# Moving the first batch's softmax maxima from the attention block into the query projection

## The chip, the cores and the metric

The program runs on one core of one Trainium2 chip. The metric is the device time of one execution in microseconds (us), lower is better. A core has TensorE (PE, matrix products into PSUM), VectorE (DVE), ScalarE (ACT), GpSimd (POOL) and SyncE (SP, which issues the DMA transfers); each runs its own list of instructions in order, and they wait for one another through semaphores.

## The reference

Four layers, each a cross attention and a feed-forward part, on `x` (16 batches x 56 rows x 256). The attention of layers 0, 1 and 3 is the same latent attention; layer 2 has a small self attention of another kind. All reductions of a row run over 1500 context positions.

```python
q_hk = (hidden_q @ Wq.T).reshape(Bv, Sv, H, K)
q_big = jnp.einsum('bshk,hkq->bshq', q_hk, w_kc_q) 
q_big = _apply_rope(q_big, sin_q[None, :, None, :], cos_q[None, :, None, :])
kv_r = _apply_rope(kv_c, sin_k[None], cos_k[None])          # 1500 x 64
q_r = jnp.einsum('bshq,hqr->bhsr', q_big, W_qr)
k_r = jnp.einsum('bld,hdr->bhlr', kv_r, W_kr)
scores = jnp.einsum('bhsr,bhlr->bhsl', q_r, k_r)
attn = jax.nn.softmax(scores, axis=-1)
ctx_c = jnp.einsum('bhsl,bld->bhsd', attn, kv_r)
...
return ctx @ Wo.T
```

In layer 0 the queries have no rope. The rotated context `kv_r` is the same in the three layers: the kernel makes it while layer 0 runs and stores it to memory, from which layers 1 and 3 load it.

## The kernel before, in words

The kernel folds the weights of each head (`W_kr`, `W_qr`, `w_kc_q`, `Wq`) so that a query of 64 elements meets the rotated context itself. A layer's latent attention is `latent_attention`: `project_queries`, then `attend`. Each is one block, in which all engines start together and which ends when all have ended.

`project_queries` goes over eight pairs of heads. In each, TensorE turns the next pair's weights (`turn_weights`), folds them (`fold_weights`, in layer 0 `fold_all` too) and makes this pair's queries for the 896 rows in two halves of 448. In layer 0 that is `direct`: three products for each half of the contraction, with a high and a low part in fp32r. In layers 1 and 3, the rope layers, it is `big` (u = 0 to 3, twelve products each), which VectorE multiplies by the tables (`rotate`, L629), GpSimd adds up (L691, L692), and `final` (L536) contracts. ScalarE copies the high part of each query half (`high`, L591), VectorE subtracts it for the low part (`low`, L635). A first pair, a hardware loop over six and a last pair (`over_pairs`). SyncE loads the weights two pairs ahead (`load`).

`attend` goes over 16 batches. For a batch, the 896 rows (16 heads x 56) stand as 7 tiles of 128. The greatest score of each row is found ahead of the scores: `maxima` (L863), three products of 500 columns a tile, and `maximum` (L1078), one reduction over 1500 columns. `max_row` (L875) turns the 7 x 128 negated maxima into one row, ScalarE's `row` (L993) copies it beside the queries, and `scores` (L895, L897) then make `score - max` in twelve tiles of 125 context positions, which ScalarE's `exponentials` (L1008) read, GpSimd adds up and `values` (L906) contracts. While batch b is worked on, the maxima of batch b + 1 are spread between its scores. For batch 0 nothing goes before: its maxima stand at the block's start,

```python
for j in range(NM):
    maxima(0, j)
...
maxima(1, 0)
max_row(0)
maxima(1, 1)
```

and in layer 0, where the keys do not yet exist, three groups of transposes of `rope_kv` (`Rotation.turn`, L159; ScalarE's `take_high`, L167; VectorE's `take_low`, L174) for batch 0 ahead of them and three for batch 1 among them. Keys for later batches are turned beside the scores. The out-projection (`output`, L834) stands in the same block, behind the last batch, and is not touched. PSUM has eight banks of 512 columns: in the rope projection two for the folded weights, one each for rT and wo, two for `big`, two for the queries `ps_q`.

## Time and profile before

| | us |
|---|---|
| median of 3 runs | 2501.13 (2500.45 to 2501.25) |
| the profiled execution, its own time | 2501.93 |
| its span in the profile | 2500.2 |
| TensorE busy | 2327.5 (93%) |
| VectorE / ScalarE / GpSimd busy | 1539.0 (62%) / 1074.9 (43%) / 1293.0 (52%) |
| maxima, L1078, 327 rows of VectorE | 561.6 |

Busy time says how long an engine worked, not whether anything waited for it. A row of the timeline gives the start in us from the span's start, the length, the engine, the line and operation with its output and inputs, how many instructions were merged, and in square brackets the idle time ahead of them with what ended it. The granted clock of TensorE is given as a share of full speed (1.00 is 2.4 GHz, 0.50 is 1.2 GHz). The profiled execution is 0.8 us above the median of the runs.

### The profile page before, as it was taken

The numbers are of one execution on the slowest core, as the hardware profiler recorded it, in microseconds if no ns is written. First come the engines' busy times: TensorE is split into PE (matmuls) and PEld (weight loads), VectorE is DVE, ScalarE is ACT, GpSimd is POOL, SyncE is SP. The second block draws the span as 40 slices with busy tenths as digits, with TensorE's granted clock in tenths as the row PEclk, the third lists the DMA queues.
The fourth block names the chain that finished last, engine by engine and source line by source line (L and its number), as shares of the span: only waits on it lengthen the run. The fifth ranks groups of instructions, "written<-read, shape, count | busy, mean of one in ns | idle before, by whom it ended". The sixth has DMA issues, their size and how long they took to land. (4 is left out here: it accounts for less than half of the span.)

```text
span 2500.2 us, 34853 instructions
## 1 busy us (share of the span) xinstructions
PE 2327.5 (93%) x11959; PEld 1669.6 (67%) x11959; DVE 1539.0 (62%) x1759; ACT 1074.9 (43%) x2118; POOL 1293.0 (52%) x746
## 2 busy tenths in 40 slices
PE   7899999996999989989999997987898999999978
PEld 5666666665899976656666665776664666666668
DVE  3478888865444447757676755453677676767524
ACT  3455565652444422234554551143221545545345
POOL 0067888771233325547777780012254677777523
PEclk8899999997999989979999997797898999999979
DMA  4222223211444431132323301004222223222033
GB/s 121 75 66 61 62 65 74 57 25 27 106 118 112 119 81 48 33 79 57 81 62 71 72 23 19 1 10 110 61 63 44 64 57 79 64 64 67 1 93 107
DMA packets 139330, 162.47 MB, mean 65 GB/s; under 512 B 68566, under 2 KB 111728, under 8 KB 139200
## 3 DMA queue, kind: packets, MB, share of 16 engines
q1 hardware_dynamic: 139200, 160.78, 25.7%
q8 instruction: 76, 1.25, 0.2%
q14 instruction: 54, 0.44, 0.1%
HBM read 130.06 MB, written 19.66 MB: 60 GB/s over the span
## 5 line engine op out<-in xcount | busy, mean ns | idle before, releaser
L1078 DVE TENSOR_REDUCE L_neg_max<-L_ps_max 128x1 fp32r<-128x1500 f32 x327 | 561.6, 1717 | 300.2 <-PE L_ps_max L863 298.1
L1163 POOL TENSOR_TENSOR L_total<-L_total,L_prob 125x896 f32<-125x896 f32 x288 | 622.2, 2160 | 41.4 <-POOL L_total L1163 0.5
L1008 ACT ACTIVATE L_prob<-L_ps_s 125x448 f32<-125x448 f32 x864 | 400.0, 561 | 313.4 <-PE L_ps_s L897 313.1
L895 PE MATMUL L_ps_s<-L_q,L_k_all 128*125 128x448 f32 x864 | 318.4, 369 | 0.0
L1163 POOL TENSOR_TENSOR L_total<-L_prob 125x896 f32<-125x896 f32 x48 | 109.4, 2280 | 284.6 <-ACT L_prob L1008 279.0
L863 PE MATMUL L_ps_max<-L_k_all,L_q 128*128 128x500 f32 x747 | 229.1, 416 | 12.2 <-DVE L_neg_max L1078 7.9
L897 PE MATMUL L_ps_s<-net_h_high,L_k_low 65*125 65x448 f32 x624 | 229.1, 367 | 0.0
L1163 POOL TENSOR_TENSOR L_total<-L_total,net_hT 125x896 f32<-125x896 f32 x96 | 209.4, 2181 | 13.1 <-POOL L_total L1163 0.5
L863 PEld LDWEIGHTS L_ps_max<-L_k_all,L_q 128*128 128x128 f32 x747 | 134.4, 194 | 106.8 <-issue 77.0
L1639 POOL TENSOR_TENSOR L0f_hid<-L0f_prod,L0f_gate 128x448 f32<-128x448 f32 x72 | 89.4, 1247 | 208.6 <-DVE L0f_prod L1611 208.6
L897 PE MATMUL L_ps_s<-net_h_high,net_h_low 65*125 65x448 f32 x528 | 196.0, 371 | 0.0
L1008 ACT ACTIVATE net_hT<-L_ps_s 125x448 f32<-125x448 f32 x288 | 136.6, 562 | 96.7 <-PE L_ps_s L897 96.7
L895 PEld LDWEIGHTS L_ps_s<-L_q,L_k_all 128*125 128x125 f32 x864 | 162.6, 188 | 20.5 <-issue 2.1
L1084 DVE RECIPROCAL L_tot<-L_tot 128x448 f32<-128x448 f32 x48 | 141.2, 2941 | 19.2 <-ACT L_tot L1015 19.2
L897 PEld LDWEIGHTS L_ps_s<-net_h_high,L_k_low 65*125 65x125 f32 x624 | 117.0, 187 | 13.1
L906 PE MATMUL L_ps_v<-L_prob,rope_kv 125*64 125x448 f32 x576 | 118.8, 547 | 0.0
L1531 PE MATMUL L0f_ps_h<-net_h_high,L0f_high 128*128 128x448 f32 x288 | 106.3, 369 | 4.2 <-DVE L0f_low L1602 4.2
L897 PEld LDWEIGHTS L_ps_s<-net_h_high,net_h_low 65*125 65x125 f32 x528 | 100.8, 191 | 11.6
L1531 PE MATMUL L0f_ps_h<-net_h_low,L0f_high 128*128 128x448 f32 x288 | 106.3, 369 | 0.0
L906 PE MATMUL L_ps_v<-L_prob,L_kv 125*64 125x448 f32 x512 | 106.1, 545 | 0.0
L1531 PE MATMUL L0f_ps_h<-net_h_high,L0f_low 128*128 128x448 f32 x288 | 106.0, 368 | 0.0
L629 DVE TENSOR_TENSOR L1p_prod<-L1p_ps_big,L1p_tab 96x448 f32<-96x448 f32 x128 | 72.9, 615 | 40.5 <-PE L1p_ps_big L524 39.0
(417 smaller groups left out, 4731.8 us busy)
## 6 DMA issues: line engine op xcount, KB each, us to landing
L0f_gate<-gates SPq DMA_DIRECT2D x72, 224.0 KB
L_k_all<-kv_high SPq DMA_DIRECT2D x40, 375.0 KB, 7.3
net_h_high<-L_q SPq DMA_DIRECT2D x48, 224.0 KB, 2.8
L3f_gate<-gates SPq DMA_DIRECT2D x16, 448.0 KB, 4.1
net_cT<-in_L_xattn_Wq SPq DMA_DIRECT2D x24, 256.0 KB, 2.8
net_cT<-in_L_xattn_Wo SPq DMA_DIRECT2D x48, 128.0 KB, 2.3
rope_raw<-in_ctx SPq DMA_DIRECT2D x16, 375.0 KB
kv_rows<-rope_kv SPq DMA_DIRECT2D x16, 375.0 KB
```

What stands on the lines that cost most here:

```text
L629: last = nc.vector.tensor_tensor(prod[:, u % 2, n, :], ps_big[0:AQ, z, 0:CH], tab[:, table, :], ALU.mult)
L863: last = nc.tensor.matmul((ps_s if apart else ps_max)[:, c, 0:MC], net.q[:, b, j * P:(j + 1) * P], k_all[b % 3][:, c * MC:(c + 1) * MC], s ...
L895: nc.tensor.matmul(ps_s[0:KP, (n - 1) % 4, 0:CH], k_all[b % 3][:, t * KP:(t + 1) * KP], net.q[:, b, c * CH:(c + 1) * CH], start=True, stop ...
L897: nc.tensor.matmul(ps_s[0:KP, (n - 1) % 4, 0:CH], k_low[b % NL][:, t * KP:(t + 1) * KP], q_max[b % 2][:, c * CH:(c + 1) * CH], start=False ...
L906: last = nc.tensor.matmul(ps_v[c * DC:(c + 1) * DC, 0:CH], kv[b % NV][:, t, :], prob[(TL * b + t) % NP][:, c * CH:(c + 1) * CH], start=(t ...
L1008: nc.scalar.activation(prob[(TL * b + t) % NP][:, c * CH:(c + 1) * CH], ps_s[0:KP, (halves(b, t, c) - 1) % 4, 0:CH], ACT.Exp).then_inc(exp ...
L1078: nc.vector.tensor_reduce(neg_max[b % 2][:, j:j + 1], three, AX.XY, ALU.max, negate=True).then_inc(max_done, 1)
L1084: nc.vector.reciprocal(tot[:], tot[:]).then_inc(inv_done, 1)
L1163: nc.gpsimd.tensor_tensor(total[b % 2][:], prob[TL * b % NP] if t == 1 else total[b % 2][:], prob[(TL * b + t) % NP], ALU.add).then_inc(po ...
L1531: last = nc.tensor.matmul(ps_h[:, NU * c + n, 0:CH], w1_of(w)[:, u, n, k, :], h[:, k, c * CH:(c + 1) * CH], start=(k == 0 and j == 0), sto ...
L1639: nc.gpsimd.tensor_tensor(hid[:, c], prod[:, c] if up else act_out[:, c], gate[:, u, c * CH:(c + 1) * CH], ALU.mult).then_inc(hid_done, 1)
```

## The change

- `FirstBatch` exists in all three layers and owns batch 0's and batch 1's keys, their low part (both in layer 0, batch 0's in the rope layers), the queries and values of batch 0 in the rope layers, and the maxima.
- Heads stand in `net.q` in the order in which they are made (pair i fills columns 112 i to 112 i + 111), so that a tile of 128 rows is complete after its last pair; `net.m`, the folded output weights, is laid out to match, with two half-height copies instead of one.
- From pair 2 on, `part(i - 2, c)` makes one product of 500 columns at three places of each pair and VectorE reduces each by itself (`maximum`); the tile's maximum of its three parts is taken at the end (`negate`). After the last pair's `big` (layer 0: `direct`) come tile 6, the first tile of batch 1 and the row.
- In layer 0, batch 0's keys are turned in pair 1 and batch 1's in pairs 2, 3 and 4, one group each (`next_turn`), all through the bank `ps_m` that the parts use.
- The rope layers have one bank for `ps_q` instead of two. In their last pair VectorE's `low(i, 0)` stands ahead of the last `rotate`.
- The loads of `FirstBatch` are issued at the projection's start, the queries' for batch 0 in two pieces near its end. In `attend` SyncE starts with batch 1 in the rope layers. In layer 0 it still starts with `load_max(0)`.
- The hardware loop over pairs is written out. `attend` starts with `maxima(1, 1)`, and ScalarE with a one-element exponential.

```diff
+        keys(0)
+        sp.dma_start(self.low[0][0:DC].bitcast(F32), self.net.kv_low[0]).then_inc(self.rest_in, 16)
+        sp.dma_start(self.values[:], self.net.kv_rows[0]).then_inc(self.rest_in, 16)
+        keys(1)
+
+    def load_queries(self, sp, columns):
+        sp.dma_start(self.q_max[0:DC, columns].bitcast(F32), self.net.q[0:DC, 0, columns].bitcast(F32)).then_inc(self.max_in, 16)
+
+    def fill_ones(self, pool):
...
+        j, c = n // 3, n % 3
+        self.nc.tensor.matmul(bank[:, 0:MC], self.net.q[:, 0, j * P:(j + 1) * P], self.keys[0][:, c * MC:(c + 1) * MC],
+                              start=True, stop=True).then_inc(self.part_mm, 1)
+
+    def maximum(self, dve, n, bank):
+        dve.wait_ge(self.part_mm, n + 1)
+        self.nc.vector.tensor_reduce(self.part[:, n // 3, n % 3:n % 3 + 1], bank[:, 0:MC], AX.X, ALU.max).then_inc(self.part_done, 1)
+
+    def negate(self, dve):
+        dve.wait_ge(self.part_done, 3 * TT)
+        self.nc.vector.tensor_reduce(self.neg_max[0][:], self.part[:], AX.X, ALU.max, negate=True).then_inc(self.neg_done, 1)
+
+    def next_products(self, pe, banks):
...
         ps_rT, ps_wo = ps("ps_rT", [P, 512]), ps("ps_wo", [P, 512])
-        ps_b = ps("ps_b", [P, 2, 512])
-        ps_a = None if rope else ps("ps_a", [P, 512])
+        ps_three = ps("ps_three", [P, 3, 512])
+        ps_b, ps_a, ps_m = ps_three[:, 0:2], ps_three[:, 2], ps_three[:, 2]
...
                 act.wait_ge(m_mm, i + 1)
-                nc.scalar.activation(net.m[:, i, :], ps_wo[:, 0:D], ACT.Copy).then_inc(m_out, 1)
+                half = slice(i // 4 * DC, (i // 4 + 1) * DC)
+                for a in (0, 1):
+                    last = nc.scalar.activation(net.m[half, 2 * (i % 4) + a, :], ps_wo[a * DC:(a + 1) * DC, 0:D], ACT.Copy)
+                last.then_inc(m_out, 1)
...
-        ps_q = ps("ps_q", [P, 2, 512])
+        NQB = 1 if rope else 2
+        ps_q = ps("ps_q", [P, NQB, 512])
         if rope:
             ps_big = ps("ps_big", [P, 2, 512])
+            ps_row = ps_big
+        else:
+            ps_m = ps("ps_m", [P, 512])[:]
+            ps_row = ps_three
+        part_banks = [ps_m] * (3 * TT - 3) + [ps_rT[:], ps_wo[:], ps_rT[:]]
         block = ctx.enter_context(nc.Block())
 
-        def over_pairs(eng, project):
-
-            project(0, 0, 1, first=True)
-            with eng.Fori(0, HP // 2 - 1) as it:
-                project(2 * it + 1, 1, it + 2)
-                project(2 * it + 2, 0, it + 2)
-            project(HP - 1, 1, None)
+        def over_pairs(project):
+
+            for i in range(HP):
+                project(i, i % 2, (i + 1) // 2 + 1 if i + 1 < HP else None, first=(i == 0))
...
-            if first_batch:
+            else:
                 first_batch.load(sp)
+            for i in range(HP - 2):
+
+                sp.wait_ge(b_mm, i + 3)
+                load(sp, i + 2, i % 2)
             if rotation:
                 rotation.load(sp, 2)
+            else:
+                for pair, columns in ((5, slice(0, first_batch.LOADED)), (HP - 1, slice(first_batch.LOADED, NQ))):
+                    sp.wait_ge(high_done, 2 * pair + 1)
+                    first_batch.load_queries(sp, columns)
 
...
-                pe.wait_ge(low_done, 2 * i + c + 1)
+                pe.wait_ge(low_done, 2 * i + c + 3 - NQB)
...
+            def part(j, c):
+
+                if rotation and j == -1:
+                    if c:
+                        pe.wait_ge(rotation.low_done, c)
+                    rotation.turn(pe, 0, c, ps_m)
+                if j < 0:
+                    return
+                n = 3 * j + c
+                if rotation and c == 0:
+                    pe.wait_ge(rotation.low_done, 3 + min(j, 3))
+                elif n == 0:
+                    pe.wait_ge(first_batch.keys_in[0], 32)
+                if c == 0:
+                    pe.wait_ge(low_done, 2 * first_batch.last_pair(j) + 3)
+                if j < TT - 1 and n:
+                    pe.wait_ge(first_batch.part_done, n)
+                first_batch.product(pe, n, part_banks[n])
+
+            def next_turn(i):
+
+                if i in (2, 3, 4):
+                    pe.wait_ge(first_batch.part_done, 3 * (i - 1))
+                    rotation.turn(pe, 1, i - 2, ps_m)
+
+            def last_parts():
+
+                pe.wait_ge(m_out, HP + 1)
+                part(TT - 1, 0)
+                part(TT - 1, 1)
+                if not rotation:
+                    pe.wait_ge(first_batch.keys_in[1], 32)
+                pe.wait_ge(first_batch.part_done, 3 * (TT - 1))
+                first_batch.next_products(pe, ps_three)
+                pe.wait_ge(first_batch.part_done, 3 * TT - 2)
+                part(TT - 1, 2)
...
+                    part(i - 2, 0)
                     big(i, par, 1)
                     if more:
                         fold_weights(pe, i + 1, 1 - par)
+                    part(i - 2, 1)
                     big(i, par, 2)
                     final(i, par, 0)
+                    part(i - 2, 2)
                     big(i, par, 3)
                     if not more:
+                        last_parts()
                         final(i, par, 1)
+                        first_batch.row(pe, ps_row)
                 else:
                     if more:
                         turn_weights(pe, i + 1, 1 - par, nth)
                     direct(i, par, 0)
+                    part(i - 2, 0)
                     if more:
                         fold_weights(pe, i + 1, 1 - par)
                     direct(i, par, 1)
+                    part(i - 2, 1)
                     if more:
                         fold_all(pe, i + 1, 1 - par)
+                    part(i - 2, 2)
+                    next_turn(i)
+                    if not more:
+                        last_parts()
+                        pe.wait_ge(first_batch.next_done, 1)
+                        first_batch.row(pe, ps_row)
...
-            return net.q[rows, c * BC:(c + 1) * BC, bass.ds((i + HP * a) * S, S)]
+            return net.q[rows, c * BC:(c + 1) * BC, (2 * i + a) * S:(2 * i + a + 1) * S]
...
+                        first_batch.take_row(act, ps_row)
                 else:
                     if more:
                         act_prep(act, i + 1, 1 - par, 0)
                     high(i, 0)
+                    if i == 1:
+                        rotation.take_high(act, 0, 0, ps_m, first_batch.keys[0])
                     if more:
                         for n in (1, 2, 3):
                             act_prep(act, i + 1, 1 - par, n)
                     high(i, 1)
+                    if i == 1:
+                        rotation.take_high(act, 0, 1, ps_m, first_batch.keys[0])
                     if more:
                         act_prep(act, i + 1, 1 - par, 4)
-
-            over_pairs(act, project)
+                    if i == 1:
+                        rotation.take_high(act, 0, 2, ps_m, first_batch.keys[0])
+                    if i in (2, 3, 4):
+                        rotation.take_high(act, 1, i - 2, ps_m, first_batch.keys[1])
+                    if not more:
+                        first_batch.take_row(act, ps_row)
...
+            def part(j, c):
+                if rotation and j == -1:
+                    rotation.take_low(dve, 0, c, ps_m, first_batch.keys[0], first_batch.low[0])
+                if j >= 0:
+                    first_batch.maximum(dve, 3 * j + c, part_banks[3 * j + c])
+
+            def last_parts():
+                for c in range(3):
+                    part(TT - 1, c)
+                first_batch.negate(dve)
+                first_batch.next_maximum(dve, ps_three)
...
                         dve_prep(dve, i + 1, 1 - par, 0)
+                    part(i - 2, 0)
                     rotate(i, 1)
                     if not first:
                         low(i - 1, 1)
+                    part(i - 2, 1)
                     rotate(i, 2)
                     if more:
                         dve_prep(dve, i + 1, 1 - par, 2)
-                    rotate(i, 3)
-                    low(i, 0)
-                    if not more:
+                        part(i - 2, 2)
+                        rotate(i, 3)
+                        low(i, 0)
+                    else:
+                        low(i, 0)
+                        part(i - 2, 2)
+                        rotate(i, 3)
+                        last_parts()
                         low(i, 1)
                 else:
                     if more:
@@ -659,24 +811,33 @@
                     if first:
                         rotation.multiply_cos(dve, 0)
                         rotation.add_rows(dve, 0)
-                    low(i, 0)
-                    low(i, 1)
+                    for c in (0, 1):
+                        if i > 1:
+                            part(i - 2, c)
+                        low(i, c)
+                        if i == 1:
+                            part(i - 2, c)
                     if more:
                         dve_prep(dve, i + 1, 1 - par, 2)
                     if first:
                         rotation.multiply_cos(dve, 1)
                         rotation.add_rows(dve, 1)
+                    part(i - 2, 2)
+                    if i in (2, 3, 4):
+                        rotation.take_low(dve, 1, i - 2, ps_m, first_batch.keys[1], first_batch.low[1])
                     if not more:
+                        last_parts()
                         rotation.multiply_cos(dve, 2)
...
-            load_low(0)
-            load_max(0)
-            load_keys(1)
...
-            if rotation:
-                for g in range(3):
-                    rotation.turn(pe, 0, g, first_bank(0, g))
-            for j in range(NM):
-                maxima(0, j)
-            if rotation:
-                pe.wait_ge(max_done, NM - 1)
-                for g in range(3):
-                    rotation.turn(pe, 1, g, first_bank(1, g))
-            maxima(1, 0)
-            max_row(0)
             maxima(1, 1)
-            pe.wait_ge(ones_set, NL)
...
-            if rotation:
-                for b in (0, 1):
-                    for g in range(3):
-                        rotation.take_high(act, b, g, first_bank(b, g), k_all[b])
-            row(0)
+            nc.scalar.activation(raw[1][0:1, 0:1], net.eps[0:1, 0:1], ACT.Exp)
```

VectorE in a middle pair of layer 1's projection. `L1p_prod` is the output of `rotate`, `L_q` of `low`, `L1first_part` of the new reductions (in `L1p_ps_three` lies their bank). Before, second pair of the loop's body:

```order
L629 TENSOR_TENSOR L1p_prod<-L1p_ps_big,L1p_tab 96x448 x2
L450 REGISTER_ALU
L451 COPY L1p_rT<-L1p_ps_rT 64x512
L625 REGISTER_ALU
L627 ISA
L629 TENSOR_TENSOR L1p_prod<-L1p_ps_big,L1p_tab 96x448 x2
L627 REGISTER_ALU
L629 TENSOR_TENSOR L1p_prod<-L1p_ps_big,L1p_tab 96x448 x2
L633 REGISTER_ALU
L635 ISA
L635 TENSOR_TENSOR L_q<-L1p_ps_q,L_q 64x8x56
```

After:

```order
L762 TENSOR_TENSOR L1p_prod<-L1p_ps_big,L1p_tab 96x448 x4
L518 COPY L1p_rT<-L1p_ps_rT 64x512
L228 TENSOR_REDUCE L1first_part<-L1p_ps_three 128x1
L762 TENSOR_TENSOR L1p_prod<-L1p_ps_big,L1p_tab 96x448 x4
L768 TENSOR_TENSOR L_q<-L1p_ps_q,L_q 64x8x56 x2
L228 TENSOR_REDUCE L1first_part<-L1p_ps_three 128x1
L762 TENSOR_TENSOR L1p_prod<-L1p_ps_big,L1p_tab 96x448 x4
L521 TENSOR_TENSOR L1p_b_low<-L1p_ps_three,L1p_b_high 128x768
L228 TENSOR_REDUCE L1first_part<-L1p_ps_three 128x1
L762 TENSOR_TENSOR L1p_prod<-L1p_ps_big,L1p_tab 96x448 x4
L768 TENSOR_TENSOR L_q<-L1p_ps_q,L_q 64x8x56 x2
```

The three reductions stand behind the copy of rT, behind the query subtraction and behind b_low, each ahead of a rotation; the register instructions of the loop are gone.

VectorE at the end of layer 1's projection. Before:

```order
L629 TENSOR_TENSOR L1p_prod<-L1p_ps_big,L1p_tab 96x448 x8
L635 TENSOR_TENSOR L_q<-L1p_ps_q,L_q 64x8x56 x4
L325 UNCONDITIONAL_BRANCH
L1050 UNCONDITIONAL_BRANCH
L1078 TENSOR_REDUCE L_neg_max<-L_ps_max 128x1
```

After:

```order
L762 TENSOR_TENSOR L1p_prod<-L1p_ps_big,L1p_tab 96x448 x4
L768 TENSOR_TENSOR L_q<-L1p_ps_q,L_q 64x8x56 x2
L228 TENSOR_REDUCE L1first_part<-L1p_ps_three 128x1
L762 TENSOR_TENSOR L1p_prod<-L1p_ps_big,L1p_tab 96x448 x4
L228 TENSOR_REDUCE L1first_part<-L1p_ps_rT 128x1
L228 TENSOR_REDUCE L1first_part<-L1p_ps_wo 128x1
L228 TENSOR_REDUCE L1first_part<-L1p_ps_rT 128x1
L232 TENSOR_REDUCE L1first_neg_max<-L1first_part 128x7
L242 TENSOR_REDUCE L1first_neg_max<-L1p_ps_three 128x1
L768 TENSOR_TENSOR L_q<-L1p_ps_q,L_q 64x8x56 x2
```

The first query half's subtraction and one reduction now stand between the last two rotations; five more reductions stand between the last rotation and the last subtraction.

TensorE in layer 0, end of pair 2 and start of pair 3 (`L0p_ps_q` are the queries, the row with x8 is `fold_all`, the rows after it the turning of pair 4's weights). Before:

```order
L546 MATMUL L0p_ps_q<-net_h_high,L0p_a_low 128x448
L414 REGISTER_ALU
L420 MATMUL L0p_ps_a<-L0p_c_sb,L0p_bt_sb 128x64 x8
L371 MATMUL L0p_ps_wo<-net_ident,net_cT 128x128 x4
L378 MATMUL L0p_ps_rT<-net_ident,net_cT 64x96 x4
```

After:

```order
L618 MATMUL L0p_ps_q<-net_h_high,L0p_a_low 128x448
L223 MATMUL L0p_ps_m<-L0first_keys,L_q 128x500
L484 MATMUL L0p_ps_three<-L0p_c_sb,L0p_bt_sb 128x64 x8
L223 MATMUL L0p_ps_m<-L0first_keys,L_q 128x500
L159 MATMUL L0p_ps_m<-net_ident,rope_kv 64x125 x4
L435 MATMUL L0p_ps_wo<-net_ident,net_cT 128x128 x4
L442 MATMUL L0p_ps_rT<-net_ident,net_cT 64x96 x4
```

A part's product stands ahead of `fold_all`, another behind it, and the turn of a group of batch 1's keys, in the same bank `L0p_ps_m`, ahead of the next pair's weights.

## Rows read from the trace of the kernel before

**Rows 1.** The page: its first line, and TensorE's share of the span.

```profile
span 2500.2 us, 34853 instructions
PE 2327.5 (93%) x11959; PEld 1669.6 (67%) x11959; DVE 1539.0 (62%) x1759; ACT 1074.9 (43%) x2118; POOL 1293.0 (52%) x746
```

**Rows 2.** Stages: stretch, length, PE, PEld, DVE, ACT, POOL busy, PEclk, DMA, GB/s.

```profile
41.10:53.10 12.00, 12.00 (x58) 9.01 (x59) 3.67 (x6) 4.54 (x8) 0.00 (x0) 0.72 0.26 74
53.10:62.40 9.30, 8.96 (x61) 7.08 (x61) 3.55 (x7) 4.84 (x9) 0.00 (x0) 1.00 0.38 100
...
100.70:103.90 3.20, 3.12 (x8) 2.81 (x9) 0.02 (x1) 0.48 (x1) 0.00 (x0) 0.50 0.00 0
...
109.20:134.70 25.50, 19.22 (x58) 12.19 (x59) 17.51 (x14) 9.15 (x14) 3.90 (x3) 0.57 0.48 105
921.00:1070.90 149.90, 141.14 (x722) 91.73 (x723) 103.18 (x174) 32.52 (x60) 72.06 (x65) 0.96 0.16 45
1070.90:1089.50 18.60, 14.67 (x34) 8.76 (x35) 13.48 (x8) 2.19 (x2) 2.60 (x2) 0.50 0.82 168
...
1923.30:1941.90 18.60, 14.68 (x35) 8.74 (x36) 13.48 (x8) 2.19 (x2) 2.56 (x2) 0.50 0.81 169
```

**Rows 3.** Timeline of TensorE, opening of layer 0: first product and first score.

```profile
109.22 2.68 PE L159 MATMUL L_ps_s<-net_ident,rope_kv 125*64 125x125 f32 x12 [4.29 <-PEq L325]
...
134.72 0.58 PE L895 MATMUL L_ps_s<-L_q,L_k_all 128*125 128x448 f32 x1
```

**Rows 4.** Costliest groups (page), then timeline rows of VectorE and TensorE in layer 0.

```profile
L1078 DVE TENSOR_REDUCE L_neg_max<-L_ps_max 128x1 fp32r<-128x1500 f32 x327 | 561.6, 1717 | 300.2 <-PE L_ps_max L863 298.1
...
128.09 0.67 DVE L174 TENSOR_TENSOR L_k_low<-L_ps_s,L_k_all 64x500 fp32r<-64x500 f32 x1 [0.53 <-ACT L_k_all L167]
...
138.71 0.84 PE L863 MATMUL L_ps_max<-L_k_all,L_q 128*128 128x500 f32 x3
```

**Rows 5.** Timeline of VectorE in one pair of layer 1's projection.

```profile
1034.23 2.36 DVE L629 TENSOR_TENSOR L1p_prod<-L1p_ps_big,L1p_tab 96x448 f32<-96x448 f32 x4 [1.46 <-PE L1p_ps_big L524]
...
1039.54 2.36 DVE L629 TENSOR_TENSOR L1p_prod<-L1p_ps_big,L1p_tab 96x448 f32<-96x448 f32 x4 [1.67 <-PE L1p_ps_big L524]
...
1043.80 2.39 DVE L629 TENSOR_TENSOR L1p_prod<-L1p_ps_big,L1p_tab 96x448 f32<-96x448 f32 x4 [1.03 <-PE L1p_ps_big L524]
```

**Rows 6.** Timeline, last pair of layer 1's projection: ScalarE, VectorE, TensorE, VectorE.

```profile
1058.23 1.10 ACT L591 ACTIVATE L_q<-L1p_ps_q 64x448 fp32r<-64x448 f32 x2 [6.79 <-PE L1p_ps_q L536]
...
1059.69 2.33 DVE L629 TENSOR_TENSOR L1p_prod<-L1p_ps_big,L1p_tab 96x448 f32<-96x448 f32 x4 [2.08 <-PE L1p_ps_big L524]
...
1064.36 3.25 PE L536 MATMUL L1p_ps_q<-L1p_y,L1p_c_sb 96*64 96x448 f32 x8 [3.53 <-POOL L1p_y L692]
...
1068.78 1.26 DVE L635 TENSOR_TENSOR L_q<-L1p_ps_q,L_q 64x448 fp32r<-64x448 f32 x2 [5.48 <-ACT L_q L591]
```

**Rows 7.** Timeline rows of layer 0; DMA view of two openings.

```profile
27.41 1.00 POOL L124 TENSOR_TENSOR rope_turned<-rope_raw,rope_sin 125x384 f32<-125x384 f32 x1
...
110.46 2.63 POOL L1155 MEMSET L_k_low<- 1x1500 f32 x2
...
29.40 0.94 DVE L130 TENSOR_TENSOR rope_raw<-rope_raw,rope_cos 125x768 f32<-125x768 f32 x1
...
63.29 0.43 DVE L458 TENSOR_TENSOR L0p_a_low<-L0p_ps_a,L0p_a_high 128x256 fp32r<-128x256 f32 x1
...
41.08 0.65 PE L371 MATMUL L0p_ps_wo<-net_ident,net_cT 128*128 128x128 f32 x4 [1.29 <-DMA net_cT<-in_L_xattn_Wo]
...
100.78 0.74 PE L546 MATMUL L0p_ps_q<-net_h_high,L0p_a_high 128*128 128x448 f32 x1 [1.25 <-DVE L0p_a_low L458]
...
143.91 0.59 PE L159 MATMUL L_ps_s<-net_ident,rope_kv 125*64 125x125 f32 x4 [1.21 <-DVE rope_kv L137]
...
net_h_high<-L_q SPq DMA_DIRECT2D x2, 224.0 KB, 5.4
...
DMA packets 771, 3.16 MB, mean 144 GB/s; under 512 B 133, under 2 KB 133, under 8 KB 770
```

150 lines of the change are left out of this document (84 added, 66 removed).

## Prediction

> **What bounds the kernel now.** The page first: TensorE is busy 93% of a 2500.2 us span [rows 1], so I looked for stretches where it is not, by the table of stages. Three stretches stand out, the openings of the latent attention in layers 0, 1 and 3: 25.5, 18.6 and 18.6 us at a granted clock of 0.57, 0.50 and 0.50 [rows 2], half of full speed, where a warm pair of the projection shows 1.00. The timeline of TensorE shows what they hold: from the first turned keys (layer 0, 109.22) or the first maxima (layers 1 and 3) to the first score product (134.72 in layer 0) [rows 3]. What they are paced by is VectorE: seven maxima of 1.72 us each over 128x1500 of PSUM [rows 4], one behind the other, and no other work beside them. In layer 0 two rounds of turned keys come on top. The projection ahead of each is another picture: in the rope layers TensorE is nearly full, while VectorE stands idle three times a pair, 1.46, 1.67 and 1.03 us, each time until a rope product is ready [rows 5]. The change moves work from the first place into the second.
>
> **The openings, removed.** In all three layers the first batch's maxima, the first of the second batch's, their row and ScalarE's copy of it leave the block. What stays ahead of the first score is one tile's three products, 1.4 us at half clock. Layers 1 and 3: 18.6 - 1.4 = **17.2 us** gained each. Their keys, low keys, values and queries are loaded within the projection, so no transfer stands ahead of the score. Layer 0 still loads the queries for the score product (`load_max(0)`) at the block's start; such a load took 5.4 us from issue to landing there, beside the key stores [rows 7], and it was covered before. It is now what comes last: 25.5 - 5.4 = **20.1 us**.
>
> **Rope layers, the added products.** From pair 2 on every pair has three products of 500 columns (0.84 us for three, warm, [rows 4], so 0.25 each) and three maxima of 500 columns. No row has a 500-column maximum: a third of the long one is 0.57, a 64x500 subtraction from PSUM 0.67 us [rows 4]. I take 0.65, near the second, which has the same length and source. VectorE: 2.0 us a pair into 4.2 us of idle. Where: the first maximum stands after the copy of rT, before a 1.46 us wait; the second after the query subtraction, before 1.67; the third after b_low, before 1.03. Each product comes at the point at which TensorE goes on to the next rope product, whose first half takes 1.2 us; 0.25 + 0.65 fits. So VectorE's share is hidden; without that cover it would cost 2.0 us a pair. TensorE's is not: 5 pairs x 0.75 = **+3.75 us** a layer. The query bank is one instead of two: a final product now waits for the subtraction of the half before it. Between the two, TensorE has a whole rope product (12 matmuls; VectorE takes 2.4 us for its rotation [rows 5], and the two keep step) and the next pair's weight turns (about 1.1 us), 3.5 us in all; VectorE finishes the rotation in 1.2 of them and subtracts in 1.26 [rows 6]. I cost it at nothing, with 1 us to spare. The second copy that fills `net.m` (0.4 us) lies in ScalarE's idle time.
>
> **Rope layers, the last pair.** VectorE now subtracts the first query half before the last rotation. ScalarE's copy of it ends at 1058.23 + 1.10 = 1059.33 [rows 6]; 1.26 us of subtraction and 0.65 of maximum put the last rotation at 1061.3 instead of 1059.69, +1.6, and the products and the maximum ahead of it add some 0.4: **+2.0 us**. Behind it the old chain stands: GpSimd's sums, the final product that starts at 1064.36, the copy, the subtraction from 1068.78 [rows 6]. The three last maxima, the maximum over their parts (0.2) and the 1.72 us maximum of the second batch, 4 us in all, lie beside it (it takes 6.8 us after the rotation's end). The row (0.95 us) and its copy (0.91) run on TensorE and ScalarE beside the last subtraction. Layers 1 and 3 each: 17.2 - 3.75 - 2.0 = **11.4 us** faster.
>
> **Layer 0.** (a) Two memsets of 1.3 us [rows 7] go ahead of GpSimd's sine products, whose end at 27.41 + 1.00 was 1.0 us before VectorE's cosine product at 29.40 [rows 7]. So that product comes 2.6 - 1.0 = 1.6 us later, and with it the context load and the weights of pair 2 behind it in SyncE's queue; TensorE waited for these weights already (41.08, 1.29 us, [rows 7]): **+1.6**. (b) Pair 1 turns the first keys in three groups (0.6 us warm [rows 7], 0.8 cold) with one wait for the bank: **+2.6**. (c) Pairs 2 to 4: three products 0.75, then a turn of the second keys. This turn uses the same bank, so it waits for the third maximum, which stands behind a_low on VectorE: a_low ends at 63.29 + 0.43, the maximum at 64.4, while TensorE, which goes on to the next pair at 62.4, would be free at 62.65. A stall of 1.8 us, and the turn 0.5: 3.0 x 3 = **+9.0**. What is queued behind the turn is the next pair's weight turning, so nothing covers it. (d) Pairs 5, 6: **+1.5**. (e) From the last pair's first product to the block's start it was 109.22 - 100.78 = 8.4 us. Now VectorE has, after the first query half is out (2.2 + 1.1 + 0.3 us), two subtractions, five short maxima, the maximum over parts, the long maximum and the cosine product (1.0): 2.5 + 3.25 + 0.2 + 1.7 + 1.0; then, beside the last of these, row and copy (1.9), with waits between engines 15.4 us: **+7.0**. Sum: 1.6 + 2.6 + 9.0 + 1.5 + 7.0 - 20.1 = **+1.6 us**, slower.
>
> **The clock in layer 0.** Idle gaps of 1.25 and 1.29 us [rows 7] were each followed by half clock (0.50 from 100.7 on, and the pair from 41.1 at a mean of 0.72, [rows 2]); after one of 1.21 (143.91, [rows 7]) the score products went on at full clock. That pair took 12.0 us its neighbour 9.3 at 1.00: 2.7 us. After three stalls of 1.8 us the price is between 0 and 3 x 3.4 = 10 (a pair with 7 us at half clock loses up to 3.4). I take 5, the middle, as the rows point both ways. Layer 0: **+6.6**.
>
> **Sum.** -11.4 - 11.4 + 6.6 = -16.2 us, from the profiled execution's 2501.93 us: 2485.7. The median of the runs is 0.8 lower, so 2484.9. A measurement of this kernel tells about 0.2% (5 us) from no change.
>
> **Two rules of the Trainium skill.** The loop over pairs is written out. In this trace the warm pairs of layer 0 show no idle time at the loop's back edge: one of them takes 9.3 us, 8.96 of it TensorE busy [rows 2]; so I give unrolling nothing. The Trainium skill, "Runtime: NRT & Kernel Launch", Instruction fetch mechanics, says that a taken branch whose target is out of the current fetch window stalls until it is fetched; by that rule there would be a gain, which is a rival below. Cutting a maximum in three costs VectorE's fixed part twice more, by my rows 3 x 0.65 - 1.72 = 0.2 us a tile. The Trainium skill, "VectorE: DVE Perf Modes", The TRN2 errata, gives PSUM sources 120 cycles plus one an element at 0.96 GHz; an estimate by that page is 0.65 us for 500 elements and 1.69 for 1500; with 1.72 traced, it agrees here.
>
> **Rivals.**
> 1. The clock holds in layer 0. For it: the 1.21 us gap. Then 2485 - 5 = 2480.
> 2. It falls after all three stalls, at 3.4 us. For it: both gaps within this stage. 2490.
> 3. The first batches' loads, six of 375 KB, stand ahead of pair 2's weights on SyncE. In layer 1's opening 3.16 MB, the same amount as these loads and the weights together, took some 19 us [rows 7]; from the projection's start at 921 [rows 2] that is 940, and the weights are wanted after a pair (149.9 / 8 = 18.7 us) and a rope product (2.4): 942. If they come 3 us late in both layers: 2491. Against it: 2 us of margin by the row.
> 4. Loop entry and exit cost what the two gaps of rows 7 show (1.29 and 1.25 us, and some 3.9 us lost at half clock behind them), and writing the pairs out removes that: 2485 - 6.4 = 2479. Against it: both gaps name a load and a_low, not the sequencer. The branch rule above would be its mechanism.
> 5. The other side: in the rope layers the rhythm of TensorE and VectorE breaks. A maximum that misses its slot delays the rope products behind it on VectorE, and the one query bank makes the final product wait. With all three maxima and one subtraction exposed it is 3 x 0.65 + 1.26 = 3.2 us a pair, over 6 pairs and 2 layers 38 us: 2523. It decides from 16.2 / 12 = 1.35 us a pair. For it: VectorE, busy 103.2 of 149.9 us in layer 1's projection [rows 2], 12.9 of 18.7 a pair, would be at 14.9 of 19.4. Against it: each slot is 0.1 to 0.7 us longer than its maximum and product.
> 6. The change does not do what it says, a transfer holding the first score anyway. In layer 0 that is in the sum; in the rope layers all four loads have most of a projection of 150 us.
>
> **How the numbers follow.** Forecast 0.38, rival 1 0.22, 2 0.14, 3 0.10, 4 0.04, 5 0.11, 6 0.01. The likeliest is 2485. The range from 2473 to 2496 takes in rivals 1 to 4 with some error in the stages' sums (the maxima at 0.57 or 0.67 move the total by under 1 us, the chain (e) by 2) and leaves out rival 5. Faster by over 0.2% (below 2496): all but rivals 5 and 6 and a tail of 3: 0.87. Within 0.2%: 0.04, part of rival 5. Slower: 0.09.
>
> **What would show it.** Right: layers 1 and 3 begin scores some 1.4 us after the block's start; a pair from 2 on takes 0.75 us more than before; the maxima of 500 columns take 0.65 us and TensorE has no new idle time on a rope product; in layer 0 pairs 2 to 4 take over 12 us, with 1.8 us idle ahead of the turn of keys, and the first score waits for a DMA of queries. Wrong: idle time of TensorE on VectorE in the rope pairs beyond 1.3 us each, a pair 2 that waits for its weights there, or first scores that come over 6 us after the block's start.

## The result, and the profile after

The changed kernel takes 2479.93 us (median of 4 runs, 2478.59 to 2485.35) beside 2500.79 of the kernel before (4 runs) on the same chip: ratio of the means 0.9921, 95% interval 0.9904 to 0.9938. Forecast were 2485 and a range from 2473 to 2496. The direction and the size came out; how the sum is split over the layers came out only in part, and that is what the experiments are about.

The page's first lines, which answer to [rows 1]:

```profile
span 2478.4 us, 33993 instructions
PE 2310.3 (93%) x11959; PEld 1663.5 (67%) x11959; DVE 1541.4 (62%) x1804; ACT 1085.4 (44%) x2145; POOL 1292.9 (52%) x746
```

TensorE has the same 11959 products, and its share is still 93%; the mean granted clock rose from 0.941 to 0.950. The table of stages of the changed kernel, in the columns of [rows 2]: layer 0's pairs 1 to 5 (five rows), its last pair from the first query product to the block's start, its opening, its first scores; then layer 1's projection and opening, and the first scores of layer 3:

```profile
42.92:55.67 12.75, 11.74 (x71) 9.49 (x71) 5.94 (x10) 7.51 (x14) 0.00 (x0) 0.87 0.35 97
55.67:66.94 11.27, 9.99 (x67) 8.04 (x66) 6.13 (x10) 6.45 (x12) 0.00 (x0) 1.00 0.31 86
66.94:78.38 11.44, 10.17 (x67) 8.18 (x66) 6.13 (x10) 6.46 (x12) 0.00 (x0) 0.99 0.30 84
78.38:91.05 12.67, 11.39 (x67) 9.14 (x66) 6.18 (x10) 6.45 (x12) 0.00 (x0) 0.88 0.25 68
91.05:100.45 9.40, 9.40 (x64) 7.68 (x63) 4.79 (x8) 6.16 (x12) 1.98 (x2) 1.00 0.17 55
110.69:123.52 12.83, 5.83 (x28) 4.11 (x29) 9.57 (x14) 3.09 (x6) 0.04 (x1) 0.96 0.00 0
123.52:126.88 3.36, 1.60 (x4) 0.81 (x4) 1.72 (x1) 1.46 (x2) 1.31 (x1) 0.50 0.60 116
126.88:132.70 5.82, 5.82 (x15) 5.07 (x16) 0.00 (x0) 3.26 (x6) 1.75 (x1) 0.50 0.71 160
916.71:1071.90 155.19, 146.94 (x753) 96.53 (x754) 118.57 (x197) 36.05 (x69) 72.83 (x66) 0.96 0.22 53
1071.90:1073.29 1.39, 1.39 (x3) 1.13 (x4) 0.00 (x0) 1.38 (x2) 1.31 (x1) 0.50 0.25 58
...
1916.63:1922.00 5.37, 5.37 (x16) 4.66 (x15) 1.72 (x1) 3.34 (x7) 1.45 (x1) 0.50 0.94 213
```

The openings fell from 25.5 and 18.6 us to 3.36 and 1.39. Layer 1's projection grew by 5.3 us and layer 0's pairs 2 to 4 by 7.6. The last row shows something the prediction had no term for: the first scores still begin at half clock (0.50), as they did before.

The timeline of TensorE in the changed kernel has the waits: layer 0's pair 1 on its weights, the turn of a group of batch 1's keys, the first score; then the end of layer 1's projection and the block's first product:

```profile
42.92 0.66 PE L435 MATMUL L0p_ps_wo<-net_ident,net_cT 128*128 128x128 f32 x4 [2.02 <-DMA net_cT<-in_L_xattn_Wo]
...
77.78 0.81 PE L159 MATMUL L0p_ps_m<-net_ident,rope_kv 125*64 125x125 f32 x4 [1.27 <-DVE L0first_part L228]
...
126.88 0.74 PE L1048 MATMUL L_ps_s<-L_q,L0first_keys 128*125 128x448 f32 x1 [1.76 <-DMA net_h_high<-L_q]
...
1063.64 0.50 PE L223 MATMUL L1p_ps_rT<-L1first_keys,L_q 128*128 128x500 f32 x1 [1.69 <-DVE L1first_part L228]
1065.35 3.26 PE L608 MATMUL L1p_ps_q<-L1p_y,L1p_c_sb 96*64 96x448 f32 x8 [1.21 <-POOL L1p_y L853]
...
1071.90 1.59 PE L1010 MATMUL L_ps_max<-L1first_keys,L_q 128*128 128x500 f32 x3 [2.47 <-PEq L389]
```

VectorE in one pair of layer 1's projection, against [rows 5]:

```profile
976.58 0.68 DVE L228 TENSOR_REDUCE L1first_part<-L1p_ps_three 128x1 f32<-128x500 f32 x1 [0.64 <-PE L1p_ps_three L223]
977.87 2.31 DVE L762 TENSOR_TENSOR L1p_prod<-L1p_ps_big,L1p_tab 96x448 f32<-96x448 f32 x4 [0.61 <-POOL L1p_y L853]
...
982.15 0.68 DVE L228 TENSOR_REDUCE L1first_part<-L1p_ps_three 128x1 f32<-128x500 f32 x1 [0.68 <-PE L1p_ps_three L223]
983.44 2.29 DVE L762 TENSOR_TENSOR L1p_prod<-L1p_ps_big,L1p_tab 96x448 f32<-96x448 f32 x4 [0.61 <-PE L1p_ps_big L596]
...
986.66 0.68 DVE L228 TENSOR_REDUCE L1first_part<-L1p_ps_three 128x1 f32<-128x500 f32 x1
987.94 2.29 DVE L762 TENSOR_TENSOR L1p_prod<-L1p_ps_big,L1p_tab 96x448 f32<-96x448 f32 x4 [0.60 <-PE L1p_ps_big L596]
```

A maximum of 500 columns takes 0.68 us, and what is left of each of the three waits is 0.60 to 0.68 us.

**The two traces side by side.** The place to compare is the end of each layer's first batch (the products of its totals). There the changed kernel leads by 5.4 us in layer 0 (164.96 against 170.38), 15.9 in layer 1 (1107.05, 1122.97) and 22.4 in layer 3 (1951.82, 1974.22). At the first score it leads by 7.8 (126.88 against 134.72), 16.2 (1073.29, 1089.52) and 25.3 us (1916.63, 1941.88). So in this pair of traces each first batch gives some of it back: 2.4, 0.3 and 2.9 us. One pair of traces can't tell what of that is the change. The first batches of layers 1 and 3, TensorE busy all through, with the mean granted clock as the first of the last three numbers: layers 1 and 3 before, layer 3 of the kernel before with its loops written out, layers 1 and 3 as changed:

```profile
1089.52:1122.97 33.45, 33.45 (x155) 23.45 (x153) 17.48 (x11) 18.25 (x38) 22.70 (x11) 0.94 0.23 54
1941.88:1974.22 32.34, 32.34 (x156) 22.52 (x154) 17.58 (x11) 17.93 (x38) 22.68 (x11) 0.97 0.23 55
...
1937.57:1972.64 35.07, 35.07 (x155) 24.76 (x153) 17.48 (x11) 18.46 (x38) 22.62 (x11) 0.89 0.21 52
...
1073.29:1107.05 33.76, 33.76 (x156) 23.66 (x154) 17.48 (x11) 18.32 (x39) 22.67 (x11) 0.93 0.43 103
1916.63:1951.82 35.19, 35.19 (x155) 24.82 (x154) 17.49 (x11) 18.58 (x39) 22.67 (x11) 0.89 0.42 99
```

The length follows the clock alone, and 35.1 us at 0.89 also occurs with the old opening of 18.6 us.

### The profile page after: what moved, and what is told of

Same layout as the page of the kernel before. It is cut to its first block and busy times, and to the rows that moved or that the text cites. A ratio compares the mean times of both kernels' runs of the same rounds, so it can differ in the third digit from the quotient of the medians.

```text
span 2478.4 us, 33993 instructions
## 1 busy us (share of the span) xinstructions
PE 2310.3 (93%) x11959; PEld 1663.5 (67%) x11959; DVE 1541.4 (62%) x1804; ACT 1085.4 (44%) x2145; POOL 1292.9 (52%) x746
## 5 line engine op out<-in xcount | busy, mean ns | idle before, releaser
L1214 DVE TENSOR_REDUCE L3first_neg_max<-L_ps_max 128x1 fp32r<-128x1500 f32 x104 | 179.0, 1721 | 121.7 <-PE L_ps_max L1010 120.8
L1214 DVE TENSOR_REDUCE L1first_neg_max<-L_ps_max 128x1 fp32r<-128x1500 f32 x104 | 179.0, 1721 | 119.8 <-PE L_ps_max L1010 118.9
L1214 DVE TENSOR_REDUCE L0first_neg_max<-L_ps_max 128x1 fp32r<-128x1500 f32 x104 | 177.8, 1710 | 60.4 <-PE L_ps_max L1010 60.1
L1050 PE MATMUL L_ps_s<-net_h_high,net_h_low 65*125 65x448 f32 x504 | 185.2, 368 | 0.0
L1221 DVE RECIPROCAL L_tot<-L_tot 128x448 f32<-128x448 f32 x48 | 141.2, 2941 | 19.1 <-ACT L_tot L1156 19.1
L1048 PE MATMUL L_ps_s<-L_q,L_k_all 128*125 128x448 f32 x360 | 132.3, 367 | 0.0
L1050 PEld LDWEIGHTS L_ps_s<-net_h_high,net_h_low 65*125 65x125 f32 x504 | 94.4, 187 | 11.0
L1048 PE MATMUL L_ps_s<-L_q,L0first_keys 128*125 128x448 f32 x264 | 98.8, 374 | 1.8 <-DMA net_h_high<-L_q 1.8
L1048 PE MATMUL L_ps_s<-L_q,L3first_keys 128*125 128x448 f32 x264 | 99.2, 376 | 0.0
L1048 PE MATMUL L_ps_s<-L_q,L1first_keys 128*125 128x448 f32 x264 | 98.5, 373 | 0.0
L1050 PE MATMUL L_ps_s<-net_h_high,L0first_low 65*125 65x448 f32 x264 | 98.1, 372 | 0.0
```

Source lines behind the costliest of these rows:

```text
L1048: nc.tensor.matmul(ps_s[0:KP, (n - 1) % 4, 0:CH], k_all[b % 3][:, t * KP:(t + 1) * KP], net.q[:, b, c * CH:(c + 1) * CH], start=True, stop ...
L1050: nc.tensor.matmul(ps_s[0:KP, (n - 1) % 4, 0:CH], k_low[b % NL][:, t * KP:(t + 1) * KP], q_max[b % 2][:, c * CH:(c + 1) * CH], start=False ...
L1214: nc.vector.tensor_reduce(neg_max[b % 2][:, j:j + 1], ps_max[:, :, 0:MC], AX.XY, ALU.max, negate=True).then_inc(max_done, 1)
L1221: nc.vector.reciprocal(tot[:], tot[:]).then_inc(inv_done, 1)
```

## The experiments

Three tables first; the kernels in them are told one by one below. They are made from the timeline of TensorE of each profiled execution, one execution a row. "Pair" is from one turning of weights (the copy of Wo into `ps_wo`) to the next; "end" from the turning of the last pair's weights, which stands in the pair before, to the block's first product; "opening" on to the first score; "batch" on to the first batch's totals.

Layers 1 and 3, us (layer 1 / layer 3):

| kernel | pair | end | opening | batch |
|---|---|---|---|---|
| before | 17.6 | 40.9 / 39.5 | 18.6 / 18.6 | 33.5 / 32.3 |
| loops written out | 17.7 | 40.8 / 39.7 | 18.6 / 18.6 | 33.3 / 35.1 |
| changed | 18.4 | 43.4 / 43.3 | 1.4 / 1.4 | 33.8 / 35.2 |
| changed, once more | 18.4 | 43.3 / 43.3 | 1.4 / 1.4 | 32.5 / 33.8 |
| layer 0 as before | 18.4 | 43.3 / 43.3 | 1.4 / 1.4 | 32.5 / 32.5 |
| third maximum early (layer 0 only) | 18.4 | 43.3 / 43.3 | 1.4 / 1.4 | 33.6 / 33.8 |
| four edits (layer 0 only) | 18.4 | 43.3 / 43.3 | 1.4 / 1.4 | 33.9 / 32.5 |
| every short maximum twice | 18.4 | 44.0 / 44.0 | 1.4 / 1.4 | 35.2 / 33.4 |
| 8 unread products | 18.4 | 44.7 / 44.6 | 0.75 / 0.75 | 31.6 / 31.6 |
| 18 unread products | 18.4 | 41.8 / 41.8 | 0.76 / 0.76 | 31.6 / 31.6 |

The last column, which ends at the first batch's totals, is the one to use with care. With the old opening (four first batches) its mean is 33.5 us, with the new one in kernels that don't touch these layers (ten) 33.4: in layers 1 and 3 the change takes nothing back there. What differs is the execution.

Layer 0, us ("pair 0" from its start to pair 1's; "sum" to the totals of the first batch):

| kernel | pair 0 | pair 1 | pairs 2-4 | pair 5 | end | opening | batch | sum |
|---|---|---|---|---|---|---|---|---|
| before | 14.4 | 12.0 | 27.8 | 9.3 | 19.1 | 25.5 | 35.7 | 143.7 |
| the same code, in the hybrid | 13.7 | 9.3 | 27.8 | 9.3 | 19.1 | 25.5 | 35.7 | 140.3 |
| loops written out | 13.7 | 9.6 | 26.8 | 8.9 | 17.2 | 25.5 | 35.7 | 137.3 |
| changed | 15.4 | 12.8 | 35.4 | 9.4 | 23.1 | 3.4 | 38.1 | 137.5 |
| changed, once more | 15.6 | 12.7 | 35.3 | 10.9 | 24.3 | 3.3 | 38.1 | 140.2 |
| third maximum early | 15.7 | 12.7 | 30.5 | 9.7 | 26.6 | 3.3 | 37.6 | 136.2 |
| four edits | 14.0 | 11.2 | 30.5 | 9.6 | 21.9 | 1.4 | 38.9 | 127.5 |
| both (four edits, 18 unread products in layers 1 and 3) | 14.2 | 11.2 | 30.5 | 9.6 | 21.9 | 1.4 | 40.8 | 129.5 |
| all, and unread products | 13.8 | 11.5 | 30.5 | 9.6 | 21.9 | 0.8 | 42.8 | 130.8 |

Three more kernels have layer 0 as changed (every short maximum twice, 8 and 18 unread products): their sums are 140.3, 137.3 and 137.8, their batches 38.1, 37.6 and 38.1. Here the batch did grow by the change: 35.7 us in all three traces of the old opening, 37.6 to 38.1 in the five of the changed layer 0.

Times of whole kernels, and the ratio (of the means) to the kernel before on the same chip:

| kernel | median us | kernel before | ratio, 95% interval |
|---|---|---|---|
| changed | 2479.9 | 2500.8 | 0.9921 (0.9904 to 0.9938) |
| loops written out | 2500.2 | 2503.3 | 0.9987 (0.9976 to 0.9999) |
| layer 0 as before | 2483.3 | 2503.3 | 0.9918 (0.9893 to 0.9943) |
| third maximum early | 2477.6 | 2503.3 | 0.9896 (0.9871 to 0.9921) |
| every short maximum twice | 2484.8 | 2503.3 | 0.9918 (0.9892 to 0.9944) |
| changed, once more | 2483.1 | 2505.5 | 0.9907 (0.9892 to 0.9922) |
| 18 unread products | 2474.5 | 2505.5 | 0.9879 (0.9864 to 0.9894) |
| four edits in layer 0 | 2468.0 | 2505.5 | 0.9844 (0.9831 to 0.9858) |
| both | 2464.4 | 2505.5 | 0.9836 (0.9823 to 0.9850) |
| all, and unread products in layer 0 | 2466.6 | 2503.4 | 0.9851 (0.9835 to 0.9866) |
| 8 unread products | 2481.5 | 2503.4 | 0.9916 (0.9901 to 0.9931) |

### The loops written out, nothing else

```
 # the kernel before
-            project(0, 0, 1, first=True)
-            with eng.Fori(0, HP // 2 - 1) as it:
-                project(2 * it + 1, 1, it + 2)
-                project(2 * it + 2, 0, it + 2)
-            project(HP - 1, 1, None)
+            for i in range(HP):
+                project(i, i % 2, (i + 1) // 2 + 1 if i + 1 < HP else None, first=(i == 0))
...
-            with sp.Fori(0, HP // 2 - 1) as it:
...
+            for i in range(HP - 2):
```

> The kernel before, with its loops over the head pairs written out on every engine and nothing else changed. Theory of the prediction (unrolling is worth nothing): 2500.8 us, within 1 us of the kernel before, and the two gaps of 1.29 and 1.25 us at the loop's entry and exit in layer 0 stay, since a load and a_low cause them. Rival 4 (the entry and the exit cost these gaps and the half clock behind them): 6 us less, 2494, and both gaps shrink. If unrolled code is slower to start, the projection's first product in layer 0 comes some 0.8 us later than 26.68, as it does in the changed kernel (27.50).

Measured: 2500.16 us, ratio 0.9987 with 1 outside the interval by a hair. The whole kernel hardly tells, but the stages do: layer 0's warm pairs take 8.94 us instead of 9.26, and pairs of layers 1 and 3 17.66 instead of 17.57. As for the start, the second pair's weights were turned at 27.68, where the kernel before has 26.68, the next kernel, whose layer 0 has the loops, 27.14, and the changed one 27.50. The trace of the kernel before had it, in rows that I had not read. VectorE and TensorE in layer 0, kernel before:

```profile
89.77 1.26 DVE L635 TENSOR_TENSOR L_q<-L0p_ps_q,L_q 64x448 f32 x2 [3.26 <-ACT L_q L591]
91.06 0.42 DVE L458 TENSOR_TENSOR L0p_a_low<-L0p_ps_a,L0p_a_high 128x256 fp32r<-128x256 f32 x1
...
82.37 0.47 PE L546 MATMUL L0p_ps_q<-net_h_high,L0p_a_high 128*128 128x448 f32 x1 [0.33 <-DVE L0p_a_low L458]
```

With the loops written out the same two rows of VectorE, and the wait ahead of the last pair:

```profile
86.11 1.26 DVE L629 TENSOR_TENSOR L_q<-L0p_ps_q,L_q 64x448 fp32r<-64x448 f32 x2 [3.26 <-ACT L_q L585]
87.40 0.42 DVE L458 TENSOR_TENSOR L0p_a_low<-L0p_ps_a,L0p_a_high 128x256 fp32r<-128x256 f32 x1
...
96.80 0.47 PE L540 MATMUL L0p_ps_q<-net_h_high,L0p_a_high 128*128 128x448 f32 x1 [1.00 <-DVE L0p_a_low L458]
```

ScalarE's copy ahead of this subtraction runs from 88.51 in the kernel before (1.09 us, so to 89.60) and from 84.99 here (to 86.08): the subtraction follows 0.17 us behind it in the loop, 0.03 behind it written out. In the last pair of the kernel before, which stands behind the loop, it follows 0.04 us behind (a copy from 103.42 of 1.09 us, the subtraction at 104.55). So it goes with the loop's body; that a register stands in its waits and addresses fits, and wasn't tested apart. A chain of such hand-overs leads to a_low, for which TensorE waits 0.33 us a pair in the loop and not at all written out. The wait ahead of the last pair shrinks from 1.25 to 1.00 us, and the clock behind it stays at full speed (the last pair's end takes 17.2 instead of 19.1 us). Rival 4 had the sign and half of the place. Its first gap is the weights' and comes and goes (0.26 us here, 0.51 in the next kernel, which has the loop); its second gave 1.9 us, clock included, and the pairs between, where it expected nothing, 1.3. Layer 0 gains 3.0 us (140.3 to 137.3) that way, and layers 1 and 3 lose some 0.5 each.

### Layer 0 as before, layers 1 and 3 as changed

```
+                if not rope:
+                    project_queries_old(net, tag, rope, weights[tag], rotation, None)
+                    attend_old(net, tag, split, following, rotation, None)
+                    return
```

> Layers 1 and 3 as changed, layer 0 as it was before. This splits the gain. By the traces before and after, layer 0 keeps 4.4 us of the gain, layer 1 11 and layer 3 7: then this kernel takes 2479.9 + 4.4 = 2484 us. By the prediction's terms (layer 0 loses 6.6 us, layers 1 and 3 gain 11.4 each) it would be 2478, faster than the whole change.

Measured: 2483.27 us, where 2484 and 2478 stood against each other. The ratio, 0.9918, lies between the changed kernel's two (0.9921, 0.9907). So nearly the whole gain is in layers 1 and 3. The sign of layer 0's part isn't settled by these totals, whose intervals are 4 to 6 us to either side; the stages settle it: up to the totals of layer 0's first batch the two traces of the code before take 143.7 and 140.3 us, the five of the changed code 137.3 to 140.3 (mean 138.6). That is a gain of 3.4 us between the means, or 2.8 if one counts that the changed code starts some 0.6 us later, and not a loss of 6.6. The trace adds a warning: layer 0 is here the code before, and its first batch ends 3.4 us sooner than in the first trace of that code (140.3 against 143.7), all of it in pairs 0 and 1, where TensorE's wait for weights is 0.51 us instead of 1.29 and the clock stays full. The [rows 2] pair at a clock of 0.72 was one execution's.

### The third short maximum ahead of the second query subtraction

```
 # the changed kernel, layer 0, pairs 2 to 7
 TensorE
-                        fold_all(pe, i + 1, 1 - par)
-                    part(i - 2, 2)
+                        fold_all(pe, i + 1, 1 - par, lambda: part(i - 2, 2))   # between its two halves
 VectorE
                             part(i - 2, c)
+                            if c:
+                                part(i - 2, 2)
                         low(i, c)
...
-                    part(i - 2, 2)                                  # behind a_low
```

> The changed kernel, with layer 0's third short product in the middle of the fold's products and its maximum ahead of the second query subtraction and of a_low. Theory (the turn of the second keys waits 1.28 us three times for the third maximum, because that stands behind the subtraction and a_low, and the clock falls once behind it): the three stalls shrink to under 0.3 us, pairs 2 to 4 take 10.0 us each at full clock, the last pair loses some of its 1.53 us wait; 3.0 + 1.2 + 0.5 = some 4.7 us less than 2479.9, 2475. Rival (the wait only moves, because a_low now comes later and the next pair's query products wait for it): pairs 2 to 4 stay at 11.3 us or more, 2479 to 2481.

Measured: 2477.61 us; the ratio is 0.9896 beside 0.9907 and 0.9921 of the changed kernel, no difference that the intervals can tell. The stages, pairs 2 and 3 (pair 4 takes the 10.23 us of pair 3) and the last pair's first products:

```profile
57.44:67.46 10.02, 10.02 (x68) 8.20 (x67) 5.03 (x8) 6.42 (x12) 0.00 (x0) 1.00 0.28 76
67.46:77.69 10.23, 10.10 (x67) 8.21 (x66) 6.22 (x11) 6.45 (x13) 0.00 (x0) 1.00 0.34 90
...
109.68:113.80 4.12, 4.12 (x12) 3.65 (x13) 1.58 (x3) 1.08 (x2) 0.00 (x0) 0.59 0.00 0
```

Pairs 2 to 4 do what the theory says: 4.9 us less, at full clock. Pairs 5 to 7 do what the rival says: with no turn of keys beside them, a_low is what TensorE waits for, 0.68 us and, ahead of the last pair, 1.68 (that wait was 0.69 in the changed kernel), and the last pair's first products then run at 0.59. "End" takes 2.4 to 3.6 us more. Both were right, each in its own pairs.

### Every short maximum twice

```
 # the changed kernel, rope layers, VectorE, pairs 2 to 7
+                    if rope and j < TT - 1:
...
+                        nc.vector.tensor_reduce(first_batch.part[:, j, c:c + 1], part_banks[3 * j + c][:, 0:MC], AX.X,
+                                                ALU.max).then_inc(twice, 1)
...
                     first_batch.maximum(dve, 3 * j + c, part_banks[3 * j + c])
```

> The changed kernel, with every short maximum of the rope layers' pairs 2 to 7 computed twice (36 further maxima of 0.65 us on VectorE). Theory (they lie in VectorE's waits for rope products, of which the trace of the changed kernel leaves 0.60 to 0.68 us in each slot): the second ones just fill what is left, 0 to 0.1 us each, 2480 to 2484 us, and a rope pair takes 18.4 to 18.7 us. Rival 5 (no cover, the rhythm breaks): 36 x 0.65 = 23 us more, 2503, and a pair takes 20.3 us.

Measured: a pair takes 18.40 us, to the hundredth what it took, with VectorE busy 16.8 us of it:

```profile
976.11:994.51 18.40, 18.19 (x98) 12.19 (x97) 16.79 (x29) 4.70 (x9) 8.98 (x9) 1.00 0.18 51
```

Its timeline shows where the second ones went, and that nothing is left in front of the rope products:

```profile
979.39 0.68 DVE L780 TENSOR_REDUCE L1first_part<-L1p_ps_three 128x1 f32<-128x500 f32 x1 [0.63 <-PE L1p_ps_three L223]
980.10 0.68 DVE L228 TENSOR_REDUCE L1first_part<-L1p_ps_three 128x1 f32<-128x500 f32 x1
980.70 2.26 DVE L763 TENSOR_TENSOR L1p_prod<-L1p_ps_big,L1p_tab 96x448 f32<-96x448 f32 x4
```

Twice the maxima the change adds are hidden in the pairs; they cost 0.7 us once a layer, in the last two pairs (44.0 instead of 43.3). Rival 5 is out with a margin, not by luck. The whole kernel took 2484.8 us, its ratio (0.9918) between the changed kernel's two.

### The changed kernel once more

> The changed kernel once more, unchanged, as the measure for the runs beside it: 2480 us. It also shows how far one execution of the same code is from another: where the granted clock falls in layer 0's pairs and in the first batches, the stages may differ by 1 to 4 us from the first trace of it; where it is 1.00 in both, by under 0.2 us.

Measured: 2483.1 us, 2477.45 to 2484.88. Stages at full clock agree with the first trace to 0.1 us (pairs of 18.4, openings, pair 2); the clock fell in pair 3 instead of pair 4 of layer 0, and again behind pair 4, in pair 5. The batches of layers 1 and 3 were 1.3 us shorter. Over the four executions time and granted clock go together: 2477.45 us at 0.951, 2482.18 and 2484.02 at 0.948, 2484.88 at 0.946.

### Products that nobody reads, ahead of and behind the last final product

```
 # the changed kernel, rope layers, TensorE, last pair
                 first_batch.next_products(pe, ps_three)
+                if rope:
+                    pe.wait_ge(low_done, 2 * HP + 1)
+                    keep_busy(6, ps_q[:, 0])
                 pe.wait_ge(first_batch.part_done, 3 * TT - 2)
                 part(TT - 1, 2)
+                if rope:
+                    keep_busy(4, ps_q[:, 0])
...
                         first_batch.row(pe, ps_row)
+                        pe.wait_ge(first_batch.part_done, 3 * TT)
+                        keep_busy(8, ps_rT[:])
```

The first kernel has all 18, the second the 8 behind the row alone.

> The changed kernel, with 18 products of 500 columns that nobody reads put into TensorE's waits at the end of the rope layers' projections (6 ahead of the third part of the last tile, 4 behind it, 8 behind the row). Theory (the last final product runs at half clock, 3.25 instead of 1.72 us, and the first batch begins at half clock, because TensorE stood idle 1.69 and 1.21 us): the final product takes 1.72 us, 1.5 less in each of two layers, 2477 us; if the clock also holds over the 2.5 us of the block's change, the first 8 us of the first batch at 0.50 are at full clock too, up to 4 us a layer more, 2469. Rival (the clock doesn't follow these gaps): the final product stays at 3.25 us, 2480.

> The changed kernel with only the 8 unread products behind the row in the rope layers, and none ahead of the final product. Which gap costs the clock? If it is the two gaps ahead of the final product (1.69 and 1.21 us), that product stays at 3.25 us and the first batches begin at half clock; from the start of the last fold's weights to the first total it takes 77 to 80 us as in the changed kernel, 2480. If the 2.5 us around the block's change are what matters, the first batch is at full clock and it is 75.7 us, 2475.

Measured, with all 18: 2474.47 us against 2483.1 beside it, on the same chip. TensorE in the same place as above:

```profile
1065.80 1.72 PE L608 MATMUL L1p_ps_q<-L1p_y,L1p_c_sb 96*64 96x448 f32 x8 [0.32 <-POOL L1p_y L864]
1067.46 0.58 PE L247 MATMUL L1p_ps_big<-net_ident_r,L1first_neg_max 128*1 128x128 f32 x7
1067.88 2.01 PE L649 MATMUL L1p_ps_rT<-L1first_keys,L_q 128*128 128x500 f32 x8
1070.83 0.92 PE L1021 MATMUL L_ps_max<-L1first_keys,L_q 128*128 128x500 f32 x3 [0.95 <-PEq L389]
```

And the stage behind it, in the columns of [rows 2]:

```profile
1073.50:1080.00 6.50, 6.50 (x34) 4.55 (x34) 3.45 (x3) 4.15 (x10) 5.51 (x3) 1.00 0.87 166
```

The final product takes 1.72 us instead of 3.26, the clock holds over the block's change, the first scores run at 1.00, and from the last fold's weights to the totals it is 74.1 to 74.2 us in both layers, where the changed kernel needs 77 to 80. So half clock cost the changed kernel 1.5 us in the final product, 0.6 in the opening and 1 to 3.6 in the batch. The batch's part is no give-back of the change: the first batches take 31.6 us here, and 32.3 to 35.2 with the old opening as with the new one.

With the 8 behind the row alone (2481.47 us) the final product stays at 3.26 us, the eight run at half clock and hold the block up by 1.3 us:

```profile
1065.31 3.26 PE L608 MATMUL L1p_ps_q<-L1p_y,L1p_c_sb 96*64 96x448 f32 x8 [1.15 <-POOL L1p_y L864]
...
1069.19 3.26 PE L649 MATMUL L1p_ps_rT<-L1first_keys,L_q 128*128 128x500 f32 x8
1073.30 0.92 PE L1021 MATMUL L_ps_max<-L1first_keys,L_q 128*128 128x500 f32 x3 [0.84 <-PEq L389]
```

Yet the block's first product is at full clock and the batch takes 31.6 us. So the half clock of the final product and that of the first batch can be had apart: here the clock came back while the eight ran, and the 0.84 us of idle time behind them left it there. From the last fold's weights to the totals it is 77.1 and 76.9 us, at the lower end of the changed kernel's 77 to 80, and the whole kernel (0.9916) shows no gain. Of the two outcomes that were expected each came in half: the final product stayed slow, and the first batch was fast.

### Four edits in layer 0, and both together

```
 # the changed kernel, layer 0
 (1) GpSimd:  multiply_sin(0), multiply_sin(1), then fill_ones, then multiply_sin(2)
 (2) the third product and maximum early, as above, in pairs 2 to 4 alone
 (3) - ps_row = ps_three            + ps_row = ps_q
     - pe.wait_ge(first_batch.next_done, 1)
     + pe.wait_ge(low_done, 2 * HP + 2)
     multiply_cos(2) in pair 6 instead of behind last_parts
 (4) + sp.wait_ge(q_mm, 2 * HP + 2)
     + sp.wait_ge(high_done, 2 * HP - 1)
     + first_batch.load_queries(sp, slice(0, NQ))       # in the projection
     - load_max(0)                                      # in the block
```

> The changed kernel with four edits in layer 0. (1) The memsets behind GpSimd's second sine product: pair 1 starts 1.3 us sooner against the projection's start. (2) The third short product and maximum earlier, in pairs 2 to 4 alone: 10.0 to 10.2 us each at full clock instead of 11.3, with no wait moved to the later pairs, 3.6 us less and up to 1.3 more by the clock. (3) The row into the query banks, ahead of the second batch's maximum, and the cosine product in pair 6: the block ends 1.5 us sooner. (4) The queries of the first batch loaded as soon as the last query product is done: the wait of 1.76 us ahead of the first score goes, and it comes 1.4 us behind the block's first product at half clock. Sum 8 to 9.5 us: 2471. Rival (the clock takes it back, since the first scores then run at half clock for longer): 2475.

> Both edits together, the products that nobody reads in the rope layers and the four edits of layer 0. If they add up, 2480 - 9 - 3 = 2468 us, and 2460 if the clock holds into the first batches of layers 1 and 3.

Measured: 2468.02 and 2464.38 us, the latter the fastest of all, 1.6% below the kernel before. Edit by edit, from the layer 0 table against the changed kernel's two traces: (1) pair 0 at 14.0 us instead of 15.4 and 15.6, and pair 1 at 11.2 instead of 12.7, since it now runs at full clock throughout:

```profile
41.39:52.58 11.19, 10.18 (x70) 8.45 (x71) 6.76 (x11) 7.50 (x14) 2.10 (x2) 1.00 0.41 110
52.58:62.62 10.04, 10.04 (x68) 8.22 (x67) 5.03 (x8) 6.42 (x12) 0.00 (x0) 1.00 0.27 76
```

(2) pairs 2 to 4 4.9 us less, and this time only 0.2 us comes back in pair 5, and the wait ahead of the last pair is 0.68 us and not 1.68; (3) the end 1.2 us or more shorter; (4) the opening 2.0 us shorter, its wait for the queries gone. Sum 127.5 us instead of 137.5 and 140.2. The batch behind it takes 38.9 instead of 38.1 us, and 40.8 with both edits: layer 0's first batch has another limit, which the next kernel shows. The two sets of edits do not quite add up: apart they gave 15.1 and 8.6 us, together 18.7; 2464.4 lies between the 2468 and the 2460 that were expected.

### Unread products in layer 0 as well

```
 # both sets of edits, and in layer 0's last pair, TensorE
+                if rotation:
+                    keep_busy(4, ps_three[:, 0])        # ahead of the second batch's first tile
...
+                        keep_busy(6, ps_three[:, 0])    # ahead of the last short products
...
+                        keep_busy(4, ps_m)              # ahead of the row
                         first_batch.row(pe, ps_row)
+                        keep_busy(6, ps_m)              # behind it
```

> The kernel with both edits (four in layer 0, 18 unread products in each rope layer), and 20 unread products more in the waits of layer 0's last pair. Theory (a first batch that begins at half clock loses up to half of some 8 us): layer 0's first scores run at 1.00 instead of 0.50, 2 us or more less than with both edits alone, 2462. Rival (layer 0's first batch is held by the third batch's keys, whose addition stands at 1.4 us idle on TensorE already): the clock is held but the time comes back as waiting, 2464.

Measured: 2466.6 us, ratio 0.9851 beside 0.9836: no gain. The clock is held (first scores at 0.36 us each, opening 0.76 us), and the batch takes 42.8 us. TensorE and GpSimd there:

```profile
125.10 0.59 PE L159 MATMUL L_ps_s<-net_ident,rope_kv 125*64 125x125 f32 x4 [1.48 <-DVE rope_kv L137]
...
153.82 1.62 PE L1044 MATMUL L_ps_max<-L_k_all,L_q 128*128 128x500 f32 x3 [5.98 <-DVE L0first_neg_max L1250]
...
137.86 1.01 POOL L123 TENSOR_TENSOR rope_turned<-rope_raw,rope_sin 125x384 f32<-125x384 f32 x1 [6.47 <-DMA rope_raw<-in_ctx]
```

GpSimd's same product in the kernel before, where it waits for nothing:

```profile
150.16 1.01 POOL L123 TENSOR_TENSOR rope_turned<-rope_raw,rope_sin 125x384 f32<-125x384 f32 x1
```

GpSimd stands 6.47 us for a later batch's context (3.91 in the changed kernel), its sine product and sums come late behind it, and TensorE at last stands 5.98 us behind VectorE and GpSimd (1.90 in the changed kernel, none of that in the kernel before). Counted from the first score, that product starts at 15.4 us before, 19.6 in the changed kernel and 20.7 here. The rival was right in kind, though what TensorE waited for were a maximum and the sums ahead of it. SyncE's list hints at the reason: the stores of the second batch's keys, which were issued within the old opening, now stand behind the first score (132.10 and 134.21 in the changed kernel) and ahead of the context load (136.34). Which of these steps should move was not tried.

## Why the prediction was right, and where it was wrong

**Rope layers, opening: right.** 18.6 - 1.4 = 17.2 us was forecast and 17.2 measured, twice.

**Rope layers, added products: right.** 0.75 us a pair was forecast; a pair went from 17.57 to 18.40, of which the run with loops written out takes 0.09: 0.74 for the products. VectorE's share is hidden with 0.65 us a slot to spare, and the one query bank costs nothing that could be seen beside them. Pair 1 starts on its weights as before (rival 3 fell: pair 1 takes 17.65 us, 17.66 in the run with loops written out, 17.54 before).

**Rope layers, last pair: right in layer 1, short in layer 3.** 0.75 for pair 6 and 2.0 for the last were forecast for the end, 2.75 in all; it grew by 2.4 in layer 1. In layer 3 it grew by 3.9: the final product ran at full clock before (1.72 us) and at half clock after (3.25). To the first score layer 1 gained 11.9 us (168.5 to 156.6 from the projection's start) and layer 3 10.2, against 11.4 forecast. Over all traces, from a rope projection's first product to its first batch's totals: 198.7 to 202.3 us in the four with the old opening, 189.3 to 191.3 in the ten with the new one and nothing else in these layers. The means are 11.2 us apart. This part of the forecast was right by its mechanism.

**A term that the sum left out: the clock behind the opening.** The sum ended at the first score, and did not ask what TensorE's clock would be when the opening is 1.4 us long. In layers 1 and 3 it made no difference in the mean, since the first batches began at half clock in both kernels; the unread products show what it costs either kernel, 3.0 to 5.8 us a layer with the final product. In layer 0 the first batch gave back 2.4 us in every trace. TensorE was busy in it for 34.45 us before and 35.97 after, at a mean granted clock of 0.95 and 0.92, and idle 0.9 us more, behind VectorE and GpSimd. So the clock is some 1.5 us of it, and the wait the rest.

**Layer 0: wrong.** +6.6 us was forecast. In the first pair of traces it was -5.4, between the means of all traces of the two codes -3.4. Term by term, from the first pair of traces, in which the changed kernel is 7.8 us ahead at the first score: (a) memsets 1.6, measured 1.0, and 1.4 to 1.6 by taking them back; right. (b) Pair 1: 2.6, measured 0.7, since the pair before already ran at 0.72 of the clock; at full clock on both sides it is 11.2 - 9.3 = 1.9. (c) Pairs 2 to 4: 9.0, measured 7.6; the stall is there, at the place and with the releaser named, but 1.28 us and not 1.8. (d) 0.75 a pair, measured 0.14 in pair 5, and pair 6 with the wait behind it became 0.4 us shorter: TensorE had waited 0.33 us for a_low in every pair, and the products went into that. (e) 7.0 from the last pair's first product, measured 4.4: 15.4 us was a sum of waits and VectorE's work, which in the trace overlap more (12.83). Its wait ahead, 1.25 us, shrank to 0.69. Opening: 20.1, measured 22.1; the queries' load left 1.76 us of wait, not 5.4. The clock's +5: in pairs 2 to 4 it fell once, and (c) holds it (1.3 us).

One of these errors is a term put at nothing: **"I give unrolling nothing."** It rested on a pair of 9.3 us with 8.96 busy [rows 2], whose 0.33 us of idle time the prediction did not follow up. TensorE waited there for a_low, at the end of a chain of hand-overs between engines, of which the one read above got 0.14 us shorter when the loop was written out. Written out and nothing else, layer 0 takes 137.3 us (one trace) instead of 143.7 or 140.3, as little as the whole change (137.3 to 140.3): what else the change does in layer 0 comes out between nothing and a loss of 3 us. Of the two rules of the Trainium skill the one on VectorE's fixed part held again (0.68 us measured, 0.65 its estimate). The rule on taken branches ("Runtime: NRT & Kernel Launch", Instruction fetch mechanics) pointed to the right side, but no run shows a stall at the branch itself; what the traces show is the shorter hand-over within the loop's body.

**The total is near partly by luck.** In the first pair of traces layer 0 was 12.0 us better than forecast, and layers 1 and 3 together gained 17.0 us (from 5.4 to 22.4 us of lead) instead of 22.8: two errors of opposite sign. Over all traces layer 0 is 10 us better than forecast, the rope layers are right (2 x 11.2), and the sum would be some 26 us, where the ratios say 20 to 23. The rest lies outside the stages compared. The stretch from layer 1's first totals to layer 3's projection takes 652.6 and 652.8 us with the old openings and 649.0 to 657.1 with the new ones, one execution each. Why it varies stays open.

**A better kernel** takes the change and takes back its side effects: memsets behind the sine products, the third maximum early only where a turn waits for it, the row in another bank, the queries loaded within the projection, and TensorE kept busy at the two rope layers' ends: 2464.4 us, 0.9836 of the kernel before.

## What to carry to other kernels

When idle time is moved or removed, carry the sum on past the point where the wait ends, to the first place at which both kernels do the same at the same clock; the engine's clock when it starts there, and the transfers and sums that the old wait had covered, are terms of their own (2.4 us in layer 0). Read 0.3 us of idle time in a repeated pair by its releaser before calling it nothing: it decides whether added work costs its full time or a fifth of it, and it is the first to go when hand-overs get shorter. And take a stage's clock from more than one execution before giving a difference a cause: the same code was 3.4 us apart in layer 0 and up to 2.7 us in a rope layer's first batch, which is as much as the give-back that the first pair of traces seemed to show in layer 3.

## What the runs showed of the hardware

- TensorE's clock and short waits. A wait of 1.00 us ahead of the last pair left it at 1.00; 1.25 us at the same place was followed by 0.50 [rows 2, 7]. But of the three waits of 1.27 to 1.28 us in layer 0's pairs, all alike, the second alone was followed by a fall in the first trace of the changed kernel, and the first and the third in the trace of it once more. The rows give no rule for a single wait.
- Products whose result nobody reads kept the clock at full speed over the block's change (a wait of 0.84 to 0.95 us remained). 18 of them in each of two layers gained 8.6 us in the whole kernel (2483.1 to 2474.5); the 8 behind the row alone showed no gain.
- Span times mean granted clock hardly differs among the kernels: 2500.2 x 0.941 = 2353 before, 2478.4 x 0.950 = 2354 after, 2464.5 x 0.954 = 2351 for the fastest. With two levels of clock, 2 x (1 - mean) x span is the time at half clock: some 295, 248 and 227 us. It fell by more than the span did, and the time at full clock grew.
- A two-input VectorE operation that reads and writes SBUF (125x768, float32) took 0.95 us with GpSimd idle as it began and 2.82 us beside GpSimd's sums, in one and the same batch (layer 0, all edits and unread products):

```profile
122.13 2.82 DVE L137 TENSOR_TENSOR rope_kv<-rope_raw,rope_turned 125x768 f32<-125x768 f32 x1
...
157.11 0.95 DVE L137 TENSOR_TENSOR rope_kv<-rope_raw,rope_turned 125x768 f32<-125x768 f32 x1
```

GpSimd was at its sums from 122.04 to 131.39, so the first of these rows has it beside it; it was idle from 154.06 to 157.59, so the second began without it. The Trainium skill, "SBUF — State Buffer", says that a VectorE operation with two SBUF inputs and a GpSimd operation that reads SBUF take a shared pair of ports one at a time; the trace agrees: the 1.87 us more are within one sum (2.1 to 2.4 us). Maxima that read PSUM show nothing of this: 1.71 or 1.72 us at 124.88 and at 155.48.
